# Two query products interleaved, fillers moved on TensorE, and an own PSUM bank for half of the last sum, in an eight-core chain of transformer blocks

## The chip, the cores and the metric

The kernel runs on the eight cores of one Trainium2 chip. Each core computes one batch element of eight, from its own input to its own output, and the cores exchange nothing. The metric is the device time of the slowest core in microseconds. The median of three runs of the kernel before is 369.05 us.

## What is computed

The input `x` is 256 tokens by 256 features for each core, and a context of 77 tokens by 192 features goes with it. Three transformer blocks are applied (L0, L1 and L3 of the reference), with another cross attention between the second and the third. All is in float32. Cut to what matters:

```python
def block(x, ctx):                       # three times, with other weights
    h = layernorm(x, ln1_g, ln1_b)
    x = attention(h, h, wq, wk, wv, wo) + bo + x        # 16 heads of 64
    h = layernorm(x, ln2_g, ln2_b)
    x = attention(h, ctx, wq2, wk2, wv2, wo2) + bo2 + x # 16 heads of 64, 77 keys
    h = layernorm(x, ln3_g, ln3_b)
    a, gate = split(h @ w1 + b1)                        # 1024 each
    return (a * gelu(gate)) @ w2 + b2 + x

def masked(x, ctx, mask):                # once, after the second block
    out = softmax(where(mask, (x@Wq)(ctx@Wk)^T / 16, -inf)) (ctx@Wv)   # 8 heads of 256
    return layernorm(out @ Wo + x) * gamma + beta
```

## The kernel before

**Phases.** The list `PHASES` names ten phases g = 0 to 9: self, cross and ff of block 0 and block 1 (g 0 to 5), the masked attention (g 6), and self, cross and ff of block 2 (g 7, 8, 9). Every engine has a function for each kind of phase (`pe_self`, `act_self`, `dve_self` and so on). The order of the instructions on each engine is written out by hand in these functions. Engines are held to each other by semaphore waits alone, and each engine takes its instructions strictly in the order written.

**Products.** Weights and activations are split into a high part (fp32r) and a low part, the rest. A product is three matmuls: high by high, and two with one low part. `product_early` (L274 to L288) writes first the two matmuls of each term that need only the high part of the activation (L279, L280), and then, in a second loop, the one that needs its low part (L286). A wait on a high or a low part stands in front of the first matmul that reads it. ScalarE (ACT) makes the high parts (`hTh`, `oTh`, `qkh`) and VectorE (DVE) the low ones (`hTl`, `oTl`, `qkl`).

**Layernorm between phases.** When the last product of a phase is done, DVE adds the sum in the PSUM bank A (`accum`) to the residual `X`, in two halves of 128 tokens (L1142). Then it takes statistics, GpSimd (POOL) the reciprocal root `rstd` (L1341), DVE normalises the first half of the tokens (`xhat[:, 0]`, L1086) and ACT the second (L807). `pe_turn_x` transposes `xhat` into two banks (L323), ACT and DVE make `hTh` and `hTl` of them, and the next phase's first product starts. In most phases TensorE (PE) works on context keys, context values or folds of the masked weights in this time. In front of phases 8 and 9 nothing is left to be done, and `pe_turn_x` issues `IDLE_PRODUCTS` instead: products of the identity with itself into bank M, whose result nobody reads (L310), 13 in each place.

**Cross attention.** `pe_cross` makes a query product for each of eight pairs of heads. The products for even pairs go to bank Q, those for odd pairs to bank M. ACT copies each into `qkT` (L933), and the scores of pair p wait for copy p (L559). The function starts with `query(0)`, `query(1)`, `scores(0)`, `query(2)`, `scores(1)`.

**Self attention.** `pe_self` goes over eight pairs of heads, p = 0 to 7. An iteration has the scores of pair p+1 (L436), the transposes of the two heads of pair p (`turn`, L451), the query and key product of pair p+2, one output product `o_project` (six matmuls into bank A), and `weigh(p)`, the probabilities by the values (L335). For p = 6 there is no query product left, and no output product is placed either; the iteration p = 7 has two output products, for pairs 5 and 6.

**Masked attention and early context.** Since phase 8's context product can be made at any time, phase 6 makes the keys and values of phase 8 (`EARLY_CONTEXT`) itself: `cross_keys` (L513) and `cross_values` (L529), the latter in four quarters for each half. They stand after the last `weigh` of phase 6. The first half of the values goes to bank S1, which is also the second bank of the transposes of `pe_turn_x` for phase 7, so that a wait on `v_copied` stands in front of these.

**The last phase.** `down(i)` adds six matmuls for each of eight tiles to the two halves of bank A. After `down(7)` DVE adds both halves to `X` (L1142), and SyncE stores each half with a DMA of its own.

Of the kernel before, what the change touches and what calls it, by code (L numbers as in the profile page):

```python
# [17 lines left out]
ALU = mybir.AluOpType  # L18
# [33 lines left out]
IDLE_PRODUCTS = {8: 13, 9: 13}  # L52
# [46 lines left out]
def build(nc, x_in, w_in, ctx_in, mask_in, ln_in, ffb_in, bias_in, mln_in, out):  # L99
# [55 lines left out]
    accum = bankA[:, :].rearrange("p (j d) -> p j d", j=JT)  # L155
    scorebank = [bankS[0], bankS[1], bankQ, bankO]
# [148 lines left out]
    def pe_turn_x(pe, g):  # L305
# [7 lines left out]
        for k in range(KT):  # L313
            for j in range(JT):
                if k == 0:
                    if masked:
                        pe.wait_ge(x_done, JT * (g - 1) + j + 1)
                    else:
                        pe.wait_ge((xhat_ready, xhat_by_act)[j], norms(g))
                if k == 1 and g + 1 == EARLY_CONTEXT:  # L320

                    pe.wait_ge(S["cross"]["v_copied"], 2 * PHASES[EARLY_CONTEXT][1] + 1)
                t = nc.tensor.transpose(turnbank(g)[k][:, j * P:(j + 1) * P], source[:, j, k * P:(k + 1) * P],  # L323
                                        ident[:, :])
                if j == JT - 1:
                    t.then_inc(xT_ready, 1)
# [25 lines left out]
    def pe_self(pe, g):  # L352
# [36 lines left out]
        def values(n):  # L389
            half, j = n // 2, n % 2  # L390
            if n == 0 and g == 0:
# [82 lines left out]
        for p in range(PAIRS):  # L474
# [12 lines left out]
            if p >= 1 and p != PAIRS - 2:  # L487
                o_project(pe, s, g, r, p - 1)
            weigh(p)
# [28 lines left out]
    def cross_valuebank(g, half):  # L518

        return bankS[1] if half == 0 else bankS[0] if g == EARLY_CONTEXT else bankA  # L520
# [13 lines left out]
    def pe_cross(pe, g):  # L534
        s, r = S["cross"], PHASES[g][1]

        def query(p):
# [6 lines left out]
            low = product_early(pe, terms, 1, *(hT_there(g) if p == 0 else ((), ())))  # L544
            low[-1].then_inc(s["q_ready"], 1)
# [33 lines left out]
        query(0)  # L579
        query(1)  # L580
# [95 lines left out]
    def pe_ff(pe, g):  # L676
# [23 lines left out]
        def down(i):  # L700
            if i % 4 == 0:
                arrive(pe, g, f"D{i // 4}")
            if i == 0:
# [3 lines left out]
            terms = [(accum[:, j, :], [f[:, i % 2, j * P:(j + 1) * P] for f in (qkh, qkl)], rhs, i == FFT - 1)  # L707
                     for j in range(JT)]
            product_early(pe, terms, 0, [(s["f_high"], FFT * r + i + 1)], [(s["f_split"], FFT * r + i + 1)],
                          starts=(0,) if i == 0 else ())[-1].then_inc(s["f_step"], 1)  # L710
# [12 lines left out]
    def pe_masked(pe, g):  # L723
# [52 lines left out]
        scores(2)  # L776
        for u in range(MPAIRS):
# [7 lines left out]
        cross_values(pe, EARLY_CONTEXT, 0)  # L785
# [351 lines left out]
    def dve_residual(dve, g, step, count):  # L1137
# [3 lines left out]
        for j in range(JT):  # L1141
            nc.vector.tensor_tensor(X[:, j, :], accum[:, j, :], X[:, j, :], ALU.add).then_inc(x_done, 1)  # L1142
# [416 lines left out]
```

## Time and profile before

| | |
|---|---|
| Runs | 368.93, 369.05 and 416.22 us |
| Profiled execution, slowest core | 368.74 us |
| Its span, first to last instruction (core 3) | 366.9 us |
| Spans of the eight cores | 365.2 to 366.9 us |
| Busy: PE, PE weight load, DVE, ACT, POOL | 355.3, 307.3, 238.9, 202.4, 190.0 us |
| Mean granted TensorE clock | 0.994 (core 3) to 1.000 |

A row of the timeline gives the start, the duration, the engine, the line of the kernel and the operation with what it writes and reads. The last bracket, where there is one, is how long the engine had been idle before and what it waited for. L numbers are lines of the kernel before. A matmul of the timeline is pipelined: 0.28 us is shown for one that takes the engine about 0.12 us. Float32 products that are not split appear as two records each, so that x26 are 13 identity products.

### The profile page before, as it was taken

The page shows a single profiled execution, that of the slowest core. Times are in us where ns is not written, and L with a number is a line of the kernel's source. Part 1 is how long each engine was busy: PE and PEld are TensorE (multiplying, and loading weights), DVE is VectorE, ACT ScalarE, POOL GpSimd, SP SyncE. Part 2 cuts the span into 40 slices and gives each one's busy share as a digit, 9 for nine tenths or more (in the row PEclk, how much of TensorE's full clock was granted, in tenths as well). Part 3 has the DMA queues.
Part 4 walks back from the last instruction along what each step waited for, and adds up shares of the span by engine and source line. Part 5 has one row for each costly group of instructions (what it writes and reads, how often), then busy time and mean ns, then how long its engine had stood idle before and what let it go on. Part 6 is the DMA issues. An engine that isn't in the chain of part 4 may idle for free.

```text
span 366.9 us, 7747 instructions; the slowest of 8 cores (365.2 to 366.9 us)
## 1 busy us (share of the span) xinstructions
PE 355.3 (97%) x2752; PEld 307.3 (84%) x2752; DVE 238.9 (65%) x555; ACT 202.4 (55%) x689; POOL 190.0 (52%) x129
## 2 busy tenths in 40 slices
PE   7999999999999999999999999999999999899896
PEld 6878888887999878888897999788778877787796
DVE  5889894576554479986476543166489995476553
ACT  3856772774544466664685443352457662574442
POOL 2389941997595899730883399901087061100200
PEclk9999999999999999999999999999999999899999
DMA  7887990358388287331552545560010000000000
GB/s 186 295 229 209 228 231 15 107 179 216 130 230 261 73 212 248 124 108 45 154 192 61 176 169 151 168 169 2 0 60 0 2 3 0 14 3 2 1 2 29
DMA packets 13864, 42.94 MB, mean 117 GB/s; under 512 B 2050, under 2 KB 3970, under 8 KB 13826
## 3 DMA queue, kind: packets, MB, share of 16 engines
q1 hardware_dynamic: 12672, 41.40, 39.2%
q10 hardware_dynamic: 1154, 1.05, 1.2%
q8 instruction: 22, 0.36, 0.4%
q14 instruction: 16, 0.13, 0.1%
HBM read 42.18 MB, written 0.26 MB: 116 GB/s over the span
## 4 chain that ended last, share of the span: by engine, by line
PE 85%; DVE 6%; ACT 3%; issue 3%; POOL 1%; DMA 1%; DVEq 0%; POOLq 0%; ACTq 0%
PE O_ps L335 8%; PE T L451 6%; PE A L279 5%; PE Q L286 4%; PE A L280 4%; PE A L286 4%; PE Q L279 4%; PE S L559 4%; PE Q L280 4%; PE S L436 3%; PE T L619 3%; PE S L645 2%; PE A L755 2%; PE S L529 2%; PE O_ps L513 1%
## 5 line engine op out<-in xcount | busy, mean ns | idle before, releaser
L1366 POOL TENSOR_TENSOR W<-stage,W 128x1024 fp32r<-128x1024 f32 x51 | 121.4, 2381 | 17.7 <-ACT W L794 8.9
L1364 POOL CAST W<-stage 128x1024 fp32r<-128x1024 f32 x49 | 50.8, 1037 | 34.6 <-PE A L286 18.8
L1341 POOL TENSOR_TENSOR rstd<-mv,halves 128x2 f32<-128x2 f32 x10 | 7.6, 760 | 100.8 <-DVE mv L1079 100.8
L976 ACT ACTIVATE S<-S,negmax 128x77 f32<-128x77 f32 x104 | 31.2, 304 | 12.4 <-DVE negmax L1220 10.2
L279 PE MATMUL Q<-hTh,W 128*128 128x256 f32 x128 | 35.5, 308 | 0.5 <-ACT hTh L814 0.5
L872 ACT ACTIVATE S<-S,negmax 128x256 f32<-128x256 f32 x66 | 29.8, 455 | 5.1 <-DVE negmax L1150 5.1
L280 PE MATMUL Q<-hTh,W 128*128 128x256 f32 x128 | 32.2, 282 | 0.0
L794 ACT ACTIVATE probT<-T 128x512 f32<-128x512 f32 x24 | 14.4, 599 | 26.8 <-PE T L451 26.8
L794 ACT ACTIVATE oTh<-O_ps 128x256 fp32r<-128x256 f32 (+1 forms) x36 | 15.8, 440 | 22.8 <-PE O_ps L335 20.8
L451 PE MATMUL T<-ident,prob 128*128 128x128 f32 x192 | 27.4, 280 | 0.3
L335 PE MATMUL O_ps<-probT,V 128*64 128x256 f32 x192 | 27.0, 392 | 0.4 <-ACT probT L794 0.3
L279 PE MATMUL A<-W,oTh 128*128 128x256 f32 x96 | 26.8, 301 | 0.5 <-ACT oTh L794 0.5
L279 PEld LDWEIGHTS Q<-hTh,W 128*128 128x128 f32 x128 | 24.4, 191 | 1.2 <-issue 0.7
L280 PE MATMUL A<-W,oTh 128*128 128x256 f32 x96 | 25.0, 282 | 0.0
L451 PEld LDWEIGHTS T<-ident,prob 128*128 128x128 f32 x192 | 20.6, 141 | 5.0 <-DVE prob L1166 1.4
L280 PEld LDWEIGHTS Q<-hTh,W 128*128 128x128 f32 x128 | 24.5, 191 | 0.0
L286 PE MATMUL Q<-hTl,W 128*128 128x256 f32 x128 | 23.0, 288 | 1.0 <-DVE hTl L1064 1.0
L1166 DVE TENSOR_TENSOR prob<-S,rsum 128x512 f32<-128x512 f32 x33 | 22.8, 691 | 1.1
L1064 DVE TENSOR_TENSOR oTl<-O_ps,oTh 128x256 fp32r<-128x256 f32 (+1 forms) x36 | 17.4, 484 | 8.4 <-ACT oTh L794 8.4
L1220 DVE TENSOR_REDUCE negmax<-S 128x4 f32<-128x308 f32 x24 | 11.4, 474 | 16.7 <-PE S L559 16.6
L1150 DVE TENSOR_REDUCE negmax<-S 128x2 f32<-128x512 f32 x33 | 21.7, 681 | 0.7 <-PE S L436 0.7
L976 ACT ACTIVATION_READ_ACCUMULATOR S<-S,negmax 128x1 f32 x104 | 22.0, 212 | 0.0
(240 smaller groups left out, 1008.6 us busy)
## 6 DMA issues: line engine op xcount, KB each, us to landing
stage<-w_in SPq DMA_DIRECT2D x54, 512.0 KB, 5.5
W<-w_in SPq DMA_DIRECT2D x20, 384.0 KB, 7.3
W<-w_in SPq DMA_DIRECT2D x8, 512.0 KB, 5.9
bias<-bias_in ACTq DMA_DIRECT2D x7, 128.0 KB, 3.7
bias<-bias_in SPq DMA_DIRECT2D x2, 128.0 KB, 4.5
mln<-mln_in SPq DMA_DIRECT2D x2, 128.0 KB, 4.8
out<-X SPq DMA_DIRECT2D x2, 128.0 KB, 1.8
X<-x_in SPq DMA_DIRECT2D x1, 128.0 KB, 3.0
```

Of the source, the lines that this page charges most:

```text
L279: nc.tensor.matmul(o, lhs[0], rhs[0], start=(n in starts), stop=False, skip_group_check=True)
L280: nc.tensor.matmul(o, *((lhs[1], rhs[0]) if late else (lhs[0], rhs[1])), start=False, stop=False, skip_group_check=True)
L286: low_passes.append(nc.tensor.matmul(o, *((lhs[0], rhs[1]) if late else (lhs[1], rhs[0])), start=False, stop=last, skip_group_check=True))
L335: m = nc.tensor.matmul(bank[hh * DH:(hh + 1) * DH, at:at + SEQ], v[:, 2 * p + hh, :], probT[0:keys, heads[hh][0], heads[hh][1] + k * SEQ:h ...
L451: t = nc.tensor.transpose(bankT[h % 2][:, k * SEQ + j * P:k * SEQ + (j + 1) * P], prob[:, h % 2, j * SEQ + k * P:j * SEQ + (k + 1) * P], i ...
L794: return nc.scalar.activation(o, i, ACT.Copy)
L872: e = nc.scalar.activation(bank[:, j * SEQ:(j + 1) * SEQ], bank[:, j * SEQ:(j + 1) * SEQ], ACT.Exp, bias=negmax[:, hh, j:j + 1], accum_out ...
L976: e = nc.scalar.activation(scores, scores, ACT.Exp, bias=negmax[:, u, i:i + 1], accum_out=sums[:, u, i:i + 1])
L1150: nc.vector.tensor_reduce(negmax[:, h % 2, 0:JT], headbank[h % 3][:, :].rearrange("p (j k) -> p j k", j=JT), AX.X, ALU.max, negate=True).t ...
L1166: nc.vector.tensor_tensor(prob[:, h % 2, :].rearrange("p (j k) -> p j k", j=JT), headbank[h % 3][:, :].rearrange("p (j k) -> p j k", j=JT) ...
L1364: nc.gpsimd.tensor_copy(high(i), staged(i)).then_inc(pool_high, 1)
L1366: nc.gpsimd.tensor_tensor(low(i), staged(i), high(i).bitcast(F32), ALU.subtract).then_inc(pool_split, 1)
```

## The change

Five things are changed. (1) `pe_cross` makes the first two query products in one call: the eight matmuls on high parts of both, then the four on low parts. (2) In phase 7 alone, `o_project` of pair 4 moves from p = 5 to p = 6. (3) In phase 6, one quarter of the first half of phase 8's values moves from the end of the phase to a place in front of the first `turn`. This half now goes to bank T0, and the wait on `v_copied` moves from the transposes to the first value product of phase 7, which writes T0 next. (4) 17 identity products stand where 13 stood. (5) In phase 9 the second half of the sum is made in bank O_ps, and in the last `down` the three products of the first half, including the one on low parts, come before those of the second. DVE's first residual addition waits for the first half alone.

```diff
-IDLE_PRODUCTS = {8: 13, 9: 13}
+IDLE_PRODUCTS = {8: 17, 9: 17}
...
+    def down_sum(g, j):
+
+        return bankO[:, 0:DM] if g == len(PHASES) - 1 and j == 1 else accum[:, j, :]
...
-                if k == 1 and g + 1 == EARLY_CONTEXT:
-
-                    pe.wait_ge(S["cross"]["v_copied"], 2 * PHASES[EARLY_CONTEXT][1] + 1)
...
+            if n == 0 and g + 1 == EARLY_CONTEXT:
+
+                pe.wait_ge(S["cross"]["v_copied"], 2 * r + 1)
...
-            if p >= 1 and p != PAIRS - 2:
+            if p >= 1 and p < PAIRS - 3 or p == PAIRS - 1:
                 o_project(pe, s, g, r, p - 1)
+            elif p == (PAIRS - 2 if g + 1 == EARLY_CONTEXT else PAIRS - 3):
+
+                o_project(pe, s, g, r, PAIRS - 4)
...
-        return bankS[1] if half == 0 else bankS[0] if g == EARLY_CONTEXT else bankA
+        if g == EARLY_CONTEXT:
+            return (bankT[0], bankS[0])[half]
+        return (bankS[1], bankA)[half]
...
+        def first_queries():
+
+            arrive(pe, g, "Q0")
+            after(pe, s["q_copied"], PAIRS * r)
+            terms = [(query_bank(p), w_tile(g, "Q0", k * 512 + p * P, P), hT[k], k == KT - 1)
+                     for p in range(2) for k in range(KT)]
+            low = product_early(pe, terms, 1, *hT_there(g), starts=(0, KT))
+            for p in range(2):
+                low[KT * p + KT - 1].then_inc(s["q_ready"], 1)
...
-        query(0)
-        query(1)
+        first_queries()
...
+            if (g, i) == (len(PHASES) - 1, FFT - 1):
+
+                for j in range(JT):
+                    product_early(pe, terms[j:j + 1], 0, there[0:1], there[1:2], starts=())[-1].then_inc(s["f_step"], 1)
+                return
...
+        pe.wait_ge(fold_done, MPAIRS * 3 + 3)
+        cross_values(pe, EARLY_CONTEXT, 0, (0,))
         for u in range(MPAIRS):
             turn(u)
...
-        cross_values(pe, EARLY_CONTEXT, 0)
+        cross_values(pe, EARLY_CONTEXT, 0, (1, 2, 3))
...
         for j in range(JT):
-            nc.vector.tensor_tensor(X[:, j, :], accum[:, j, :], X[:, j, :], ALU.add).then_inc(x_done, 1)
+            if j == 1 and g == len(PHASES) - 1:
+                dve.wait_ge(step, count + 1)
+            nc.vector.tensor_tensor(X[:, j, :], down_sum(g, j), X[:, j, :], ALU.add).then_inc(x_done, 1)
```

Three places of TensorE's order follow. Line numbers differ between the two kernels, since the change adds lines. The first is the head of phase 8: M<-ident are the identity products, T<-ident,xhat the transposes, Q and M the first two query products, and S<-kT,qkT the first scores. Before:

```order
L310 MATMUL M<-ident 128x128 x13
L323 MATMUL T<-ident,xhat 128x128 x4
L279 MATMUL Q<-hTh,W 128x256
L280 MATMUL Q<-hTh,W 128x256
L279 MATMUL Q<-hTh,W 128x256
L280 MATMUL Q<-hTh,W 128x256
L286 MATMUL Q<-hTl,W 128x256 x2
L279 MATMUL M<-hTh,W 128x256
L280 MATMUL M<-hTh,W 128x256
L279 MATMUL M<-hTh,W 128x256
L280 MATMUL M<-hTh,W 128x256
L286 MATMUL M<-hTl,W 128x256 x2
```

The same place of the changed kernel, up to the first scores:

```order
L315 MATMUL M<-ident 128x128 x17
L325 MATMUL T<-ident,xhat 128x128 x4
L284 MATMUL Q<-hTh,W 128x256
L285 MATMUL Q<-hTh,W 128x256
L284 MATMUL Q<-hTh,W 128x256
L285 MATMUL Q<-hTh,W 128x256
L284 MATMUL M<-hTh,W 128x256
L285 MATMUL M<-hTh,W 128x256
L284 MATMUL M<-hTh,W 128x256
L285 MATMUL M<-hTh,W 128x256
L291 MATMUL Q<-hTl,W 128x256 x2
L291 MATMUL M<-hTl,W 128x256 x2
```

The two low products of Q now stand behind the four high ones of M, so that only two products are left between the last low product of Q and the first scores, where there were six. Phases 1 and 4 have the same, without identity products.

The second place is on TensorE in phase 6: S, Q and O_ps from mkT are the scores, M<-ident,prob and T<-ident,prob the transposes of the probabilities, A<-V,probT the weighing, and the rows from ctx and W the context keys and values of phase 8. Before:

```order
L735 MATMUL Q<-mkT,xhat 128x156 x4
L619 MATMUL M<-ident,prob 77x128 x4
...
L755 MATMUL A<-V,probT 128x256 x8
L513 MATMUL Q<-ctx,W 128x78 x8
L529 MATMUL S<-W,ctx 77x256 x4
L513 MATMUL O_ps<-ctx,W 128x78 x8
L529 MATMUL S<-W,ctx 77x256 x2
L323 MATMUL M<-ident,xhat 128x128 x2
```

The same place of the changed kernel:

```order
L759 MATMUL Q<-mkT,xhat 128x156 x4
L539 MATMUL T<-W,ctx 77x256
L637 MATMUL M<-ident,prob 77x128 x4
...
L779 MATMUL A<-V,probT 128x256 x8
L521 MATMUL Q<-ctx,W 128x78 x8
L539 MATMUL T<-W,ctx 77x256 x3
L521 MATMUL O_ps<-ctx,W 128x78 x8
L539 MATMUL S<-W,ctx 77x256 x2
L325 MATMUL M<-ident,xhat 128x128 x2
```

One product of the four moved up in front of the first transposes of probabilities; the keys of the second half (O_ps) have one product less ahead of them.

The third place is on TensorE at p = 6 of phase 7: the second half of the last scores (M and S from qkl), the transposes T, and the weighing into O_ps. Before:

```order
L436 MATMUL M<-qkl,qkh 128x256
L436 MATMUL S<-qkl,qkh 128x256
L451 MATMUL T<-ident,prob 128x128 x8
L335 MATMUL O_ps<-probT,V 64x256 x4
L451 MATMUL T<-ident,prob 128x128 x4
```

The same place of the changed kernel:

```order
L441 MATMUL M<-qkl,qkh 128x256
L441 MATMUL S<-qkl,qkh 128x256
L456 MATMUL T<-ident,prob 128x128 x8
L284 MATMUL A<-W,oTh 128x256
L285 MATMUL A<-W,oTh 128x256
L284 MATMUL A<-W,oTh 128x256
L285 MATMUL A<-W,oTh 128x256
L291 MATMUL A<-W,oTl 128x256 x2
L337 MATMUL O_ps<-probT,V 64x256 x4
L456 MATMUL T<-ident,prob 128x128 x4
```

The six products of the output stand between the transposes and the weighing; they are gone from in front of the weighing of p = 5, one iteration earlier.

## Rows read from the trace of the kernel before

**Rows 1.** The page: busy time by engine, and the chain that ended last

```profile
PE 355.3 (97%) x2752; PEld 307.3 (84%) x2752; DVE 238.9 (65%) x555; ACT 202.4 (55%) x689; POOL 190.0 (52%) x129
...
PE 85%; DVE 6%; ACT 3%; issue 3%; POOL 1%; DMA 1%; DVEq 0%; POOLq 0%; ACTq 0%
```

**Rows 2.** Spans and granted clock of the cores

```profile
core 0: 366.2 us, clock 0.999
...
core 3: 366.9 us, clock 0.994
```

**Rows 3.** Waits of PE, core 3: total us, times, longest us

```profile
PE Q L286 <- DVE hTl L1064: 1.0, 3, 0.4
```

**Rows 4.** Timeline of phase 6 and the head of phase 7, core 3

```profile
240.82 0.66 PE L619 MATMUL M<-ident,prob 128*77 128x128 f32 x4 [0.54 <-DVE prob L1261]
...
252.36 1.89 PE L529 MATMUL S<-W,ctx 96*77 96x256 f32 x8
...
256.03 0.86 ACT L794 ACTIVATE kT<-O_ps 64x312 f32<-64x312 f32 x2 [1.15 <-PE O_ps L513]
256.39 0.41 DVE L1086 TENSOR_SCALAR xhat<-X,mv,rstd 128x256 f32<-128x256 f32 x1 [0.58 <-POOL rstd L1341]
...
256.92 0.51 ACT L807 ACTIVATE xhat<-xhat,rstd 128x256 f32<-128x256 f32 x1
257.48 0.33 PE L323 MATMUL M<-ident,xhat 128*128 128x128 f32 x1 [0.29 <-ACT xhat L807]
```

**Rows 5.** Timeline of p = 6 and the start of p = 7 of phase 7, core 3

```profile
299.09 0.69 DVE L1166 TENSOR_TENSOR prob<-S,rsum 128x512 f32<-128x512 f32 x1
...
301.24 1.79 PE L335 MATMUL O_ps<-probT,V 128*64 128x256 f32 x8 [0.34 <-ACT probT L794]
...
301.95 0.62 PEld L335 LDWEIGHTS O_ps<-probT,V 128*64 128x64 f32 x6 [0.56 <-DVE probT L1174]
...
302.98 0.42 PEld L451 LDWEIGHTS T<-ident,prob 128*128 128x128 f32 x4 [0.41 <-DVE prob L1166]
```

**Rows 6.** Timeline of the head of phase 8, core 1

```profile
307.72 3.07 PE L310 MATMUL M<-ident 128*128 128x128 f32 x26
...
311.12 0.70 PE L323 MATMUL T<-ident,xhat 128*128 128x128 f32 x4 [0.34 <-DVE xhat L1086]
...
313.50 0.72 PE L286 MATMUL Q<-hTl,W 128*128 128x256 f32 x2 [0.43 <-DVE hTl L1064]
...
314.25 0.39 ACT L933 ACTIVATE qkT<-Q 128x256 f32<-128x256 f32 x1 [1.27 <-PE Q L286]
...
314.78 0.77 PE L559 MATMUL S<-kT,qkT 128*128 128x156 f32 x4
```

**Rows 7.** Timeline of the head of phase 9, core 1

```profile
339.85 3.07 PE L310 MATMUL M<-ident 128*128 128x128 f32 x26
...
343.12 0.51 ACT L807 ACTIVATE xhat<-xhat,rstd 128x256 f32<-128x256 f32 x1 [2.79 <-POOL rstd L1341]
343.26 0.76 PE L323 MATMUL M<-ident,xhat 128*128 128x128 f32 x2 [0.34 <-DVE xhat L1086]
```

**Rows 8.** Timeline of the last products and additions, core 3

```profile
362.80 0.42 DVE L1064 TENSOR_TENSOR qkl<-S,qkh 128x256 fp32r<-128x256 f32 x1 [0.70 <-ACT qkh L794]
...
363.39 0.40 PE L286 MATMUL A<-W,qkl 128*128 128x256 f32 x2
363.83 0.76 DVE L1142 TENSOR_TENSOR X<-A,X 128x256 f32<-128x256 f32 x2 [0.61 <-PE A L286]
```

**Rows 9.** The chain that ended last at the end, core 3: start us, us

```profile
363.20 0.12 PE A L280
```

**Rows 10.** Timeline of core 3: the identity products of phases 8 and 9

```profile
307.94 3.07 PE L310 MATMUL M<-ident 128*128 128x128 f32 x26
...
341.28 3.07 PE L310 MATMUL M<-ident 128*128 128x128 f32 x26
```

**Rows 11.** Windows of core 3: window us, PE busy, PEclk, DMA

```profile
315.00:316.00 1.00, 1.00 (x6) 0.50 0.00 0
```

More of the change, by code:

```diff
@@ L543, in query @@
                      for k in range(KT)]
-            low = product_early(pe, terms, 1, *(hT_there(g) if p == 0 else ((), ())))
-            low[-1].then_inc(s["q_ready"], 1)
+            product_early(pe, terms, 1, (), ())[-1].then_inc(s["q_ready"], 1)
+        def first_queries():
[6 more added lines that the diff above has]
+                low[KT * p + KT - 1].then_inc(s["q_ready"], 1)
         def scores(p):
@@ L706, in down @@
             rhs = w_tile(g, f"D{i // 4}", (i % 4) * DM, DM)
-            terms = [(accum[:, j, :], [f[:, i % 2, j * P:(j + 1) * P] for f in (qkh, qkl)], rhs, i == FFT - 1)
+            terms = [(down_sum(g, j), [f[:, i % 2, j * P:(j + 1) * P] for f in (qkh, qkl)], rhs, i == FFT - 1)
                      for j in range(JT)]
-            product_early(pe, terms, 0, [(s["f_high"], FFT * r + i + 1)], [(s["f_split"], FFT * r + i + 1)],
-                          starts=(0,) if i == 0 else ())[-1].then_inc(s["f_step"], 1)
+            there = (s["f_high"], FFT * r + i + 1), (s["f_split"], FFT * r + i + 1)
+            if (g, i) == (len(PHASES) - 1, FFT - 1):
+                for j in range(JT):
+                    product_early(pe, terms[j:j + 1], 0, there[0:1], there[1:2], starts=())[-1].then_inc(s["f_step"], 1)
+                return
+            product_early(pe, terms, 0, there[0:1], there[1:2],
+                          starts=() if i > 0 else (0, 1) if g == len(PHASES) - 1 else (0,))[-1].then_inc(s["f_step"], 1)
         up(0)
```

## The prediction, written before the changed kernel was run

> **What bounds the kernel now.** I read the page first [rows 1]. TensorE (PE) is busy for 355.3 of 366.9 us and has 85% of the chain that ended last. The reader is to see two things in it: PE is nearly always at work, so an edit can only gain where PE waits, and about 15% of the chain stands on DVE, ACT and issue, at places where PE's own work hides behind theirs. Then the cores [rows 2]: core 3 is the slowest with 366.9 us at a mean clock of 0.994, core 0 has 366.2 at 0.999. The windows of core 3 show the reason: the granted clock is 0.50 at 315 us [rows 11], the lower of the two levels, 1.2 GHz. From the identity products of phase 8 to those of phase 9 core 3 takes 341.28 - 307.94 = 33.34 us [rows 10], and core 1, with the same program, 339.85 - 307.72 = 32.13 us [rows 6, 7]. So the fall cost 1.21 us on that core. Last I read the timeline at each edited place, and asked which engine's end releases what follows.
>
> The sum is made against the profiled execution, 368.74 us, of which 366.9 are its span. The median of the three runs, 369.05, stands 0.3 above it.
>
> **The query products (three cross phases).** PE waits three times for `hTl` behind the four high products of Q, 1.0 us in all [rows 3]. Four high products of M, 0.12 us each [rows 9], now fill these waits of about 0.3 to 0.4. That looks like 1.0 us, but `scores(0)` needs `qkT` of pair 0, which ACT copies after Q's last low product. That low product waits for `hTl` and doesn't move. On core 1 ACT copies from 314.25 to 314.64, and the scores start at 314.78 [rows 6]. Ahead of them stood six products of M, now two. They can start at 314.64 plus the 0.05 that PE takes after an ACT end (256.92 + 0.51 to 257.48 [rows 4]), so at 314.69. The wait on `hTl` has become a wait on `qkT`, and the gain is 0.09 each: 3 x 0.09 = 0.27 us. Queued behind the new wait are query(2) and scores(1), which move with it. Bounds: 0 and 1.0.
>
> **The quarter of values in phase 6.** PE waits 0.54 us for the first probabilities [rows 4]. The four quarters take 1.89 us with the tail of the last, I take 0.43 each, so one fits. Its bank T0 and its weights are needed earlier than before; the last reader of T0 is a fold copy ahead of the scores, and the weights were asked for in phase 5, so I cost these waits at nothing. What stood behind is then 0.43 earlier at the end of the phase. Does anybody wait for it there? DVE's `xhat` (256.39 + 0.41) does not depend on it. But ACT's `xhat` starts at 256.92 only because ACT was copying keys from 256.03 to 256.89, and these keys had kept ACT waiting 1.15 us for PE [rows 4]. `rstd` was there when DVE began at 256.39. With keys 0.43 earlier ACT's copy ends at 256.46, its `xhat` is 0.43 to 0.46 earlier, and the transpose that waited for it until 257.48 too. Gain 0.43. If `rstd` or DVE binds instead, it is 0.
>
> **The output product in phase 7.** Its six matmuls are about 0.72 us [rows 9]. Where it goes PE has 0.34 and 0.56 of waiting in `weigh(6)` [rows 5], so nearly all of it is covered. But what ends these waits is DVE: its copy of the probabilities comes after a normalisation that starts at 299.09 and two maxima, and that start hangs on ACT's exponentials and on the last query product, both ahead of the moved product. So `weigh(6)` ends when it did. The transposes come up to 0.5 earlier, ACT can copy and begin the next exponentials about 0.2 earlier, but DVE's copy at its old place lets only some 0.14 through to the transpose that waits until 302.98 [rows 5]. I take 0.14, an estimate from these rows; bounds 0 and 0.72.
>
> **The identity products.** Thirteen take 3.07 us, 0.236 each, and PE then waits 0.34 for DVE's `xhat` [rows 6, 7]. Four more are 0.94, of which 0.34 is covered: the first transpose is late by up to 0.60. The 3.07 contains the tail of the last record (0.28 shown for 0.12 used), so I take 0.5 in phase 8. In phase 9 ACT's half of `xhat` ends only at 343.12 + 0.51 = 343.63, and its transpose could start at 343.68. The new start of the first transpose is 343.26 + 0.5 = 343.76, of the second 343.88. So 0.2 is lost there. Cost 0.7 us in all; bounds 0.3 and 1.2.
>
> **The last sum.** DVE's two additions take 0.76 us behind the last product, and one pass of this size 0.42 [rows 8]. The first now runs while PE finishes the second half in its own bank, which gives 0.34. Against it stands that the low product of the first half, now third of six, needs `qkl`, there at 362.80 + 0.42 = 363.22, where the fourth product went before at 363.27 or so. PE loses one product's time, 0.12. Gain 0.22, for the store of the second half starts at the second addition's end as before. Bounds 0 and 0.34.
>
> **Sum at full clock:** -0.27 - 0.43 - 0.14 + 0.70 - 0.22 = -0.36 us.
>
> **The clock.** On core 3 PE worked densely through the identity products, then waited 0.3 to 0.5 us each at `xhat`, `hTh` and `hTl`, and then the clock fell. On core 1 the same waits passed without a fall [rows 6]. So this stretch is near the edge, and which side a core falls on is chance. At phase 9, where eight high products stand before the low ones and only two waits are left, neither core fell. The change adds 0.94 us of products here, takes away the 0.34 and the 0.43, and brings a wait of about 0.5 before the scores. I expect the fall to become rare. Then core 3 would end at 366.9 - 1.21 = 365.7, and core 0, which started late, is the slowest at 366.2. That is -0.7, and with -0.36 the forecast is 368.74 - 0.7 - 0.36 = 367.7 us.
>
> The Trainium skill has a rule that speaks against it ("TensorE: Matmul & The Clock Gate", section "Why this matters for your kernels"): drops in the middle of a kernel come from long idle gaps between matmul bursts, and it is these that one should avoid. By it the fall had nothing to do with the short waits, the four products buy nothing, and the time is 368.4. The trace speaks against the rule here: no wait ahead of the fall is longer than 0.6 us.
>
> **The rivals.**
> - *The fall stays.* Some core still drops in phase 8, as core 3 does now. For it: PE still waits 0.5 at `hTh` and newly before the scores. Then only the sum counts: 368.74 - 0.36 = 368.4. Chance 0.27.
> - *The short waits are not its cause,* and more products do nothing to the clock. Against it: the clock fell right behind them. The same 368.4, chance 0.05.
> - *The moved output product pays in full*, because PE and not DVE bounds p = 6. For it: PE is 97% busy. Against it: the three waits in [rows 5]. 0.58 more: 367.1. Chance 0.07.
> - *Slower than before:* one more fall of the clock on the slowest core, in phase 9 or behind the new wait before the scores. It costs 1.21, against 0.36 gained: 369.6. It decides from the first additional fall on, since one costs more than the whole sum gives. For it: `hTh` and `qkT` waits now follow each other closely. Chance 0.08.
> - *The fills are off the path:* quarter, output product and queries give nothing, since DVE and ACT bind at all three. That takes 0.84 back, with the fall gone 368.5. The rows of the quarter speak against it. Chance 0.05.
>
> **How the numbers follow.** The forecast has 0.48 and its own range is 367.2 to 368.2. Reaching to both sides: down to 367.1 for the paying output product, and to 366.9 should the identity products cost only 0.3 of the 0.7 and the queries somewhat more; up to 368.4 and 368.5 for the rivals, and to 368.9 with the 0.3 by which other runs of the same kernel stand above the profiled one. So 366.9 to 369.0, which leaves out the slower rival and some of the others' upper ends. Over 2%, about what a measurement of this kernel can tell from no change, would be under 361.7 or over 376.4. No term reaches that: even the three upper bounds of gain give 1.0 + 0.43 + 0.72, and six falls of the clock would be needed for slower. Faster by over 2% has 0.01, slower 0.01, within 2% 0.98.
>
> **What would show it.** Right: in phase 8 no wait at `hTl` but one of some 0.5 before the first scores with ACT's `qkT` as releaser; no wait at `xhat` before the transposes, and DVE's `hTh` 0.5 later behind the last addition than before; the transpose of ACT's `xhat` in phase 7 starting about 0.4 earlier after the last `weigh`; `weigh(6)` still waiting for DVE's copy; the last addition 0.2 nearer to the last product; no clock of 0.50 at 315 us on any core. Wrong: a 0.50 window on a core in phase 8, a wait at T0 in phase 6, or the chain from phase 7 to phase 8 shorter by more than 0.3.

## The result, and the profile after

| | before | after |
|---|---|---|
| Median | 369.02 us (368.37 to 416.22, 12 runs) | 367.63 us (367.41 to 368.27, 12 runs) |
| Ratio after to before | | 0.9965, 95% interval 0.9956 to 0.9974 |
| Profiled execution, slowest core | 368.74 us | 368.1 us |
| Its span | 366.9 us (core 3) | 366.3 us (core 5) |

Runs that a slower die had disturbed, such as the 416.22, are left out of every ratio here. The kernel is 1.39 us faster, 0.35%. The forecast was 367.7. The total came out right, in part by luck: four of its five terms at full clock were too large, and the clock gave more than was forecast, as the sections below show.

The page of the changed kernel, first busy time by engine, then the chain that ended last:

```profile
PE 353.8 (97%) x2768; PEld 305.8 (83%) x2768; DVE 239.0 (65%) x555; ACT 202.3 (55%) x689; POOL 190.0 (52%) x129
...
PE 85%; DVE 5%; ACT 3%; DMA 3%; issue 3%; POOL 1%; SPq 1%; DVEq 0%; POOLq 0%
```

Against [rows 1] PE has 16 records more, eight identity products of two records each, and still 1.5 us less busy time. The two pages are of different cores, and core 3 of [rows 1] had a stretch at half clock [rows 11]. The cores:

```profile
core 1: 365.7 us, clock 1.000
...
core 5: 366.3 us, clock 1.000
```

All eight have 0.998 or more in this execution, where [rows 2] shows one of the two that had 0.994 and 0.995. Of the 104 cores in all recorded executions of the changed kernel on this chip 4 have 0.995, so the falls became rare and did not vanish. The slowest is now core 5, only because it began late: its first addition to `X` ended at 61.81 us, core 1's at 61.46.

**Stages.** DVE's last addition to `X` in a phase is a good marker, and from one to the next every core at full clock takes the same time within 0.04 us. So single terms can be read to some hundredths, far below what the totals show. The table has medians over the cores at full clock; g is the phase that ends a stage.

| Stage, us | g=1 | 2 | 3 | 4 | 5 | 6 | 7 | 8 | 9 |
|---|---|---|---|---|---|---|---|---|---|
| before | 32.67 | 24.55 | 55.39 | 32.67 | 24.66 | 20.54 | 57.32 | 32.12 | 22.35 |
| after | 32.67 | 24.55 | 55.39 | 32.67 | 24.65 | 20.54 | 56.87 | 32.41 | 22.24 |

(The addition that ends phase 0 is the start; g=6 ends at the masked phase's addition.) The changed kernel gains 0.45 in the stage of phases 6 and 7, loses 0.29 in that of phase 8, gains 0.11 in the last: -0.27 us at full clock. Cores 3 and 5 of the profile before took 33.34 and 33.35 us in phase 8, about 1.22 more than the others. No core of the profile after did.

The waits of PE, core 5 of the changed kernel (total us, times, longest us):

```profile
PE S L578 <- ACT qkT L960: 1.0, 3, 0.3
PE M L325 <- DVE xhat L1113: 0.7, 2, 0.4
```

The wait on `hTl` of [rows 3], 1.0 us in three pieces, is gone, and a wait on `qkT` of 1.0 us in three pieces is there instead. The head of phase 8, core 1 of the changed kernel, beside [rows 6]:

```profile
307.83 3.96 PE L315 MATMUL M<-ident 128*128 128x128 f32 x34
...
311.63 0.60 PE L325 MATMUL T<-ident,xhat 128*128 128x128 f32 x4
312.05 0.56 ACT L841 ACTIVATE hTh<-T,lnT 128x256 fp32r<-128x256 f32 x1 [0.71 <-PE T L325]
...
313.89 0.71 PE L291 MATMUL Q<-hTl,W 128*128 128x256 f32 x2
...
314.65 0.38 ACT L960 ACTIVATE qkT<-Q 128x256 f32<-128x256 f32 x1 [1.26 <-PE Q L291]
...
315.17 0.77 PE L578 MATMUL S<-kT,qkT 128*128 128x156 f32 x4 [0.33 <-ACT qkT L960]
```

The identity products end behind the layernorm now: the transposes wait for nothing. What that costs is read at ACT, which copies `hTh` as soon as the transpose of its own half of `xhat` is done. Core 1 before:

```profile
310.71 0.51 ACT L807 ACTIVATE xhat<-xhat,rstd 128x256 f32<-128x256 f32 x1 [3.87 <-POOL rstd L1341]
...
311.64 0.56 ACT L814 ACTIVATE hTh<-T,lnT 128x256 fp32r<-128x256 f32 x1 [0.42 <-PE T L323]
```

and core 1 of the changed kernel:

```profile
310.82 0.51 ACT L834 ACTIVATE xhat<-xhat,rstd 128x256 f32<-128x256 f32 x1 [3.86 <-POOL rstd L1370]
```

From the end of ACT's `xhat` to the start of `hTh` there were 311.64 - 311.22 = 0.42 us, and now there are 312.05 - 311.33 = 0.72: 0.30 more. The scores start 315.17 - 315.03 = 0.14 us behind the end of ACT's copy, as they did before (314.78 - 314.64).

The end of phase 6, core 3 of the changed kernel, beside [rows 4]:

```profile
250.30 0.76 DVE L1350 TENSOR_TENSOR X<-A,X 128x256 f32<-128x256 f32 x2 [2.70 <-PE A L779]
...
255.09 0.86 ACT L821 ACTIVATE kT<-O_ps 64x312 f32<-64x312 f32 x2 [1.15 <-PE O_ps L521]
255.88 0.41 DVE L1113 TENSOR_SCALAR xhat<-X,mv,rstd 128x256 f32<-128x256 f32 x1 [0.58 <-POOL rstd L1370]
255.97 0.51 ACT L834 ACTIVATE xhat<-xhat,rstd 128x256 f32<-128x256 f32 x1
...
256.35 0.52 PE L325 MATMUL M<-ident,xhat 128*128 128x128 f32 x2 [0.43 <-DVE xhat L1113]
...
256.90 0.56 ACT L841 ACTIVATE hTh<-M,lnT 128x256 fp32r<-128x256 f32 x1 [0.42 <-PE M L325]
```

Core 3 before, for the two ends of this stretch:

```profile
250.81 0.76 DVE L1321 TENSOR_TENSOR X<-A,X 128x256 f32<-128x256 f32 x2 [2.70 <-PE A L755]
...
257.84 0.56 ACT L814 ACTIVATE hTh<-M,lnT 128x256 fp32r<-128x256 f32 x1 [0.42 <-PE M L323]
```

In the changed kernel the first transpose waits for DVE's `xhat`; the second, in the same row, stands behind ACT's, which ends at 255.97 + 0.51 = 256.48, and ACT's `hTh` follows 0.42 later. In phase 7 at p = 6, core 3, PE still waits as in [rows 5]:

```profile
301.01 0.62 PEld L337 LDWEIGHTS O_ps<-probT,V 128*64 128x64 f32 x6 [0.57 <-DVE probT L1203]
...
302.01 0.42 PEld L456 LDWEIGHTS T<-ident,prob 128*128 128x128 f32 x4 [0.38 <-DVE prob L1195]
```

And the last sum, core 1, beside [rows 8]:

```profile
361.76 0.42 DVE L1091 TENSOR_TENSOR qkl<-S,qkh 128x256 fp32r<-128x256 f32 x1 [0.70 <-ACT qkh L821]
...
361.81 0.36 PE L284 MATMUL A<-W,qkh 128*128 128x256 f32 x1
...
362.24 0.38 PE L291 MATMUL A<-W,qkl 128*128 128x256 f32 x1
...
362.46 0.28 PE L284 MATMUL O_ps<-W,qkh 128*128 128x256 f32 x1
...
362.66 0.42 DVE L1171 TENSOR_TENSOR X<-A,X 128x256 f32<-128x256 f32 x1 [0.48 <-PE A L291]
...
363.01 0.42 DVE L1171 TENSOR_TENSOR X<-O_ps,X 128x256 f32<-128x256 f32 x1
```

From the first product of the last `down` to the end of the last addition these are 363.43 - 361.81 = 1.62 us. Before, on core 3, the first product of the last `down` started at 362.84, and 364.59 - 362.84 = 1.75.

So the profiles leave two questions. Are the terms of the sum those of the edits? And did the four more identity products keep the clock up, or the shorter waits, or was it chance?

### The profile page after: what moved, and what is told of

The parts are those of the page before. It is cut to its first block, busy times and chain, and to the rows that moved or that the text cites. A ratio compares the mean times of both kernels' runs of the same rounds, so it can differ in the third digit from the quotient of the medians.

```text
span 366.3 us, 7781 instructions; the slowest of 8 cores (364.8 to 366.3 us)
## 1 busy us (share of the span) xinstructions
PE 353.8 (97%) x2768; PEld 305.8 (83%) x2768; DVE 239.0 (65%) x555; ACT 202.3 (55%) x689; POOL 190.0 (52%) x129
## 4 chain that ended last, share of the span: by engine, by line
PE 85%; DVE 5%; ACT 3%; DMA 3%; issue 3%; POOL 1%; SPq 1%; DVEq 0%; POOLq 0%
PE O_ps L337 9%; PE T L456 6%; PE A L284 5%; PE Q L291 4%; PE A L291 4%; PE A L285 4%; PE Q L284 4%; PE Q L285 4%; PE S L578 4%; PE S L441 3%; DMA stage<-w_in 3%; PE T L637 3%; PE S L663 3%; PE M L315 2%; PE A L779 2%
## 5 line engine op out<-in xcount | busy, mean ns | idle before, releaser
L284 PEld LDWEIGHTS A<-W,oTh 128*128 128x128 f32 x96 | 18.1, 189 | 3.9 <-issue 2.3
```

Of the source, the lines that this page charges most:

```text
L284: nc.tensor.matmul(o, lhs[0], rhs[0], start=(n in starts), stop=False, skip_group_check=True)
```

## The experiments

They ran in three groups, each on another chip and each with its own runs of the kernel before, whose medians were 373.51, 375.64 and 370.58 us. All three chips had stretches at a granted clock of 0.81 early in the kernel, which the first chip had not (see the last section). They lengthen the stages of phases 2, 3, 5 and 6 by up to 2.6 us and make the totals noisy. They don't touch phases 7 to 9, so the stages there decide. "A fall" is a stage of phase 8 or 9 that is at least 0.6 us longer than on the undisturbed cores.

**17 products alone.**

```diff
-IDLE_PRODUCTS = {8: 13, 9: 13}
+IDLE_PRODUCTS = {8: 17, 9: 17}
```

> The kernel before with 17 identity products in place of 13 at phases 8 and 9 and nothing else. Theory (clock): most of the 1.39 us that the change gained is the clock of TensorE that no longer falls in phase 8, and the four more products are what keeps it up. They cost about 0.3 us of TensorE time on an undisturbed core (0.30 in phase 8, 0.01 in phase 9, from the trace of after) and take the falls of 1.21 us away, so the time is about 0.7 to 0.9 us below before, with no window at granted clock 0.50 in phase 8. Rival (fills): the gain is that of the moved products, the identity products only cost: 0.3 us above before. The step of the prediction as it was written (0.7 us of cost, falls gone) gives 0.7 - 0.7 = no change.

373.54 us, ratio 1.0011 (0.9989 to 1.0033). The stages of phases 7, 8 and 9 are 57.32, 32.41 and 22.35: phase 8 costs 0.29 and phase 9 nothing. No fall in 16 stages. The expected gain of 0.7 to 0.9 us in the median did not come, and the interval reaches from 0.4 below to 1.2 above, so that this total tells neither theory from the other.

**The changed kernel with 13.**

```diff
-IDLE_PRODUCTS = {8: 17, 9: 17}
+IDLE_PRODUCTS = {8: 13, 9: 13}
```

> The changed kernel with 13 identity products again, the other four edits kept. Theory (clock): full-clock gain of the other edits 0.43 (quarter) + 0.13 (last sum) + 0.03 (output product) + 0.0 (queries) = 0.6 us, but falls in phase 8 stay: about 0.6 us below before, 0.8 above the changed kernel. Rival (the eight high products together fill the wait at hTl and that keeps the clock up): no falls, and 0.3 us below the changed kernel, so 1.7 below before.

372.75 us, ratio 0.9976 (0.9947 to 1.0004). Stages: 56.87, 32.12, 22.22. The other edits give their 0.45 and 0.12 without the four more products, and again no fall in the profile, where the theory had expected some.

**The queries alone.**

```diff
-        query(0)
-        query(1)
+        first_queries()
```

> The kernel before with the first two query products' high matmuls together, nothing else. Theory: on every core without a fall nothing is gained, since the first scores already waited for ACT's copy of the query in the kernel before (scores 0.14 us behind the copy's end in both kernels); from the transposes of phase 1 to those of phase 2 it takes 32.27 us as before. Prediction's step: 0.09 us in each of three phases, 0.27 in all. Rival: it keeps the clock up in phase 8 and gains 0.7 us or more.

373.34 us, ratio 0.9991 (0.9965 to 1.0017). The three stages that hold the edit, phases 1, 4 and 8, are undisturbed, and at 32.67, 32.67 and 32.12 they show no change. Core 4 of this kernel:

```profile
314.87 0.71 PE L286 MATMUL Q<-hTl,W 128*128 128x256 f32 x2
...
315.62 0.38 ACT L941 ACTIVATE qkT<-Q 128x256 f32<-128x256 f32 x1 [1.27 <-PE Q L286]
...
316.15 0.77 PE L568 MATMUL S<-kT,qkT 128*128 128x156 f32 x4 [0.33 <-ACT qkT L941]
```

**No identity products in the changed kernel.**

```diff
-IDLE_PRODUCTS = {8: 17, 9: 17}
+IDLE_PRODUCTS = {}
```

> The changed kernel without any identity products in front of phases 8 and 9, which are needed for no result. Theory (clock): without them TensorE waits some 3.5 us in each place and the clock falls on all cores, in phases 8 and 9 both; at 1.21 us for a fall, less the 0.3 us that the products delay, 2 x 1.21 - 0.3 = 2.1 us above the changed kernel or more, if a fall after an empty stretch lasts longer. Rival (the products only cost): 0.3 us below the changed kernel.

375.5 us, ratio 1.004 (1.0012 to 1.0068). The clock falls on all eight cores in both phases: stages of 32.73 to 33.64 and 23.87 to 24.48 us. The two together are 1.95 to 3.46 us longer than the 32.41 and 22.24 of the changed kernel, where 2.1 or more were expected. First PE's wait on core 0, then its windows (window us, width, busy us of PE, PEld, DVE, ACT and POOL, PEclk, DMA share, GB/s):

```profile
316.27 1.12 PE L325 MATMUL T<-ident,xhat 128*128 128x128 f32 x4 [3.25 <-DVE xhat L1113]
```

```profile
313.00:316.00 3.00, 0.02 (x1) 0.00 (x0) 2.26 (x8) 0.14 (x1) 0.77 (x1) 0.98 0.00 0
316.00:317.00 1.00, 0.73 (x4) 0.72 (x4) 0.21 (x1) 0.37 (x2) 0.42 (x1) 0.50 0.00 0
```

**17 products alone, and 13 in the changed kernel, a second time**, the same edits as the first two, on another chip.

> Kernel before with 17 identity products instead of 13 in front of phases 8 and 9, nothing else; a second look, since in the first one the clock also fell earlier in the kernel and hid the falls of phase 8. Stage from the end of the last addition to X of phase 7 to that of phase 8: 32.41 us on every core at full clock (32.12 before), phase 9 22.35 (as before). Theory A (17 products keep the clock up by themselves): no core shows a stage of 33.3 us, and the median is 0.5 to 1.1 us below the kernel before. Theory B (the shorter waits of the other edits, or chance, kept the clock up in the changed kernel): cores with about 33.6 us appear in some executions as with 13 products, and the median is 0.1 to 0.4 us above the kernel before.

> The changed kernel with 13 identity products again instead of 17 in both places; a second look on other executions. Phase 8 stage 32.11 us and phase 9 22.23 on cores at full clock. Theory A (the 17 products matter): one to three cores of an execution show a phase 8 stage of 33.3 us, clock 0.994 to 0.995, and the median is only 0.4 to 0.8 us below the kernel before. Theory B (they do not): no such core, the median about 1.6 us below the kernel before and 0.3 below the changed kernel.

375.1 us, ratio 0.9987 (0.9978 to 0.9997), and 374.17 us, ratio 0.996 (0.9946 to 0.9973). Stages 57.32, 32.41, 22.36 and 56.88, 32.12, 22.24, and no fall in either profile. The first is 0.54 us below the kernel before although its stages say that it loses 0.29, about as theory A expected. The second is 1.47 below, where its stages give 0.57: that is what theory B expected. The count of falls on this chip, below, shows why both can be.

**The last products in another order.** The edit, in the changed kernel, with o0, o1 for the two halves:

```diff
-                for j in range(JT):
-                    product_early(pe, terms[j:j + 1], 0, there[0:1], there[1:2], starts=())[-1].then_inc(s["f_step"], 1)
+                (o0, lhs0, _, _), (o1, lhs1, _, _) = terms
+                pe.wait_ge(*there[0])
+                for n, (o, lhs, w_, stop) in enumerate(((o0, lhs0[0], rhs[0], False), (o0, lhs0[0], rhs[1], False),
+                                                        (o1, lhs1[0], rhs[0], False), (o0, lhs0[1], rhs[0], True),
+                                                        (o1, lhs1[0], rhs[1], False), (o1, lhs1[1], rhs[0], True))):
+                    if n == 3:
+                        pe.wait_ge(*there[1])
...
```

> The changed kernel, with the last down product in another order: both high products of the first half, one high product of the second half, then the low product of the first half, then the rest of the second half. With it one more product stands before the wait on the low part qkl, and the first half is complete before the second's high products are. If the stall of 0.33 us between the two halves is only TensorE's order, the last addition to X ends 0.1 to 0.2 us earlier than in the changed kernel (phase 9 stage 22.05 to 22.15 instead of 22.24 us). If the low part's arrival and DVE's two additions of 0.42 us are the bound, the stage stays within 0.05 us of 22.24. Total: at most 0.2 us below the changed kernel.

374.35 us, ratio 0.9963 (0.9951 to 0.9976). The last stage is 22.21 to 22.23 instead of 22.24 us. Core 2 of this kernel:

```profile
364.67 0.42 DVE L1099 TENSOR_TENSOR qkl<-S,qkh 128x256 fp32r<-128x256 f32 x1 [0.70 <-ACT qkh L829]
...
365.15 0.39 PE L737 MATMUL A<-W,qkl 128*128 128x256 f32 x1
...
365.57 0.42 DVE L1179 TENSOR_TENSOR X<-A,X 128x256 f32<-128x256 f32 x1 [0.48 <-PE A L737]
...
365.92 0.41 DVE L1179 TENSOR_TENSOR X<-O_ps,X 128x256 f32<-128x256 f32 x1
```

The first addition starts 0.90 us behind the start of DVE's `qkl`, and so it does in the changed kernel (362.66 - 361.76). The second follows at 0.35. PE's order has next to no part in it (0.02 us): the chain is `qkl`, one low product, two additions.

**The output product alone.**

```diff
-            if p >= 1 and p != PAIRS - 2:
+            if p >= 1 and p < PAIRS - 3 or p == PAIRS - 1:
                 o_project(pe, s, g, r, p - 1)
+            elif p == (PAIRS - 2 if g + 1 == EARLY_CONTEXT else PAIRS - 3):
+
+                o_project(pe, s, g, r, PAIRS - 4)
```

> Kernel before with only the output product of pair 4 moved into the iteration p = 6 of the self attention phases (and in the last one, p = 7 as before), nothing else. My reading of the two profiles is a gain of 0.02 to 0.04 us, since weigh(6) still waits for the low part of the probabilities. So the stages of the self attention phases (55.39 us for phase 2 to 3, 57.32 for phase 6 to 7) stay within 0.05 us: 57.28 to 57.32. The prediction had 0.14 us for it: 57.18. A gain in full would be 0.7 us: 56.6.

375.32 us, ratio 0.9992 (0.9978 to 1.0006). In this edit, as in the changed kernel, only phase 7's product moves. Its stage is 57.28 to 57.31 against 57.32: 0.02 us. Then 0.43 of the 0.45 is the quarter's with its bank and its wait, by subtraction: that edit did not run alone, but the rows of phase 6 show the same 0.43 (below).

**15 products in front of phase 8, and the changed kernel beside it.**

```diff
-IDLE_PRODUCTS = {8: 17, 9: 17}
+IDLE_PRODUCTS = {8: 15, 9: 17}
```

> The changed kernel with 15 identity products in front of phase 8 instead of 17, and 17 in front of phase 9 as in the changed kernel. If the price of 0.29 us in phase 8 is only the end of the last identity product, which with 13 lay about 0.6 us ahead of the layernorm's end, then two products (0.46 us) still fit: phase 8 stage 32.11 to 32.17 us, phase 9 22.24, so 0.25 to 0.30 us less than the changed kernel at full clock. If the products cost by their number (0.07 us each in the mean of the four), the stage is 32.26.

> The changed kernel again, beside the one with 15 products on the same chip. Stages 32.67, 24.55, 55.39, 56.87, 32.41 and 22.24 us wherever the clock is full. Total 0.25 to 0.3 us above the one with 15 products, if neither shows a stage of 33.3 us.

369.70 us, ratio 0.9973 (0.9957 to 0.9989), and 370.02 us, ratio 0.9981 (0.9962 to 0.9999). Phase 8's stage is 32.12 with 15 and 32.40 with 17. Core 1 with 15 products:

```profile
308.89 3.51 PE L315 MATMUL M<-ident 128*128 128x128 f32 x30
...
311.83 0.41 DVE L1113 TENSOR_SCALAR xhat<-X,mv,rstd 128x256 f32<-128x256 f32 x1 [0.59 <-POOL rstd L1370]
...
312.30 0.70 PE L325 MATMUL T<-ident,xhat 128*128 128x128 f32 x4
```

Core 1 with 17, on the same chip:

```profile
309.88 3.96 PE L315 MATMUL M<-ident 128*128 128x128 f32 x34
...
312.82 0.41 DVE L1113 TENSOR_SCALAR xhat<-X,mv,rstd 128x256 f32<-128x256 f32 x1 [0.59 <-POOL rstd L1370]
...
313.68 0.60 PE L325 MATMUL T<-ident,xhat 128*128 128x128 f32 x4
```

With 15 the transposes start 312.30 - 312.24 = 0.06 us behind the end of `xhat`, with 17 it is 313.68 - 313.23 = 0.45. No fall in either profile. The one with 15 is the faster of the two: 0.32 us below the changed kernel in the medians, and 0.28 in phase 8's stage. The intervals of the two ratios overlap; the stages don't.

**Nine products, in the changed kernel and in the kernel before.**

```diff
-IDLE_PRODUCTS = {8: 17, 9: 17}
+IDLE_PRODUCTS = {8: 9, 9: 9}
```

> The changed kernel with 9 identity products in both places. Theory A (the clock falls where the layernorm leaves TensorE unoccupied for long enough, and 13 stood near the edge): it falls on some or all of the cores, fewer than the eight of eight with none, stages of phase 8 of 32.7 to 33.4 us there. If no core falls, 13 is not near the edge on this chip, and the two falls in the kernel before have another cause.

> The kernel before with 9 identity products in both places. Theory B (the changed kernel's other edits, which take waits from the stretch ahead of the identity products and behind them, keep the clock up): it falls on more cores than the changed kernel with 9 does, by two of eight or more. Theory A (only the number of identity products counts): it falls on as many, give or take one. Phase 8 stage without a fall 32.1 us, phase 9 22.35.

370.79 us, ratio 1.0002 (0.9981 to 1.0024), and 371.57 us, ratio 1.0031 (1.0011 to 1.005). The clock falls on some cores only. In the profile of the changed kernel with nine it does in 1 of 8 stages of phase 8 and in 4 of 8 of phase 9, in the kernel before with nine in 2 and in 6. Core 0 in the head of phase 9 of each is telling. The kernel before with nine products, a wait and then windows:

```profile
345.43 0.75 PE L323 MATMUL M<-ident,xhat 128*128 128x128 f32 x2 [1.24 <-DVE xhat L1086]
```

```profile
346.00:347.00 1.00, 0.47 (x4) 0.26 (x3) 0.55 (x2) 0.56 (x1) 1.00 (x1) 1.00 0.00 0
347.00:348.00 1.00, 1.00 (x8) 1.00 (x8) 0.85 (x3) 0.54 (x1) 0.01 (x1) 0.81 0.00 0
348.00:349.00 1.00, 1.00 (x6) 1.00 (x6) 0.35 (x2) 0.00 (x0) 0.00 (x0) 0.50 0.00 0
```

The changed kernel with nine, the same:

```profile
345.43 0.75 PE L325 MATMUL M<-ident,xhat 128*128 128x128 f32 x2 [1.24 <-DVE xhat L1113]
```

```profile
347.00:348.00 1.00, 1.00 (x8) 0.90 (x8) 0.85 (x3) 0.54 (x1) 0.01 (x1) 1.00 0.00 0
348.00:349.00 1.00, 1.00 (x8) 0.89 (x8) 0.35 (x2) 0.17 (x1) 0.00 (x0) 1.00 0.00 0
```

The same products at the same microsecond behind the same wait of 1.24 us: on one the clock falls between 347 and 348 us, on the other it stays. It falls while PE is already at work again, behind a stretch with little work. What makes the difference I did not find in the trace. The falls of phase 9 begin 4.3 to 5.0 us behind the last addition of phase 8, on cores whose waits at `xhat` (1.24) and `hTh` (0.53) are the same to 0.01 us, so no one instruction brings them on.

**How often it falls.** From the profiles, falls by stage (eight cores each), and, from the executions compared on the last chip, how many of cores 0 to 3 had a mean clock below 0.990. There 0.991 and 0.992 are the rule, and in the profiled executions each fall took about 0.005 off; cores 4 to 7 are left out, since a second stretch at 0.81 blurs them.

| Identity products | phase 8 | phase 9 | last chip, cores 0 to 3 |
|---|---|---|---|
| 0 | 8 of 8 | 8 of 8 | |
| 9, before | 2 of 8 | 6 of 8 | 36 of 40 |
| 9, changed | 1 of 8 | 4 of 8 | 22 of 36 |
| 13 (before, and four experiments) | 2 of 40 | 0 of 40 | 28 of 140 |
| 15 | 0 of 8 | (17 there) | 0 of 48 |
| 17 (changed twice, and three experiments) | 0 of 40 | 0 of 48 | 2 of 44 |

So more products mean fewer falls, within each kernel: 36 of 40 with nine and 28 of 140 with 13 in the kernel before, 22 of 36 with nine and 0 of 48 and 2 of 44 with 15 and 17 in the changed one. But the step from 13 to 17 is not isolated here, since the other edits come with it, and with nine products the changed kernel falls less often than the kernel before.

The middle chip isolates it. There a mean clock of 0.970 is the rule on cores 4 to 7, and some have 0.965 or less; these have spans of 373.8 us in the kernel before (median), the others 372.5, which is the size of a fall. Counted over the executions compared:

| Kernel, products | cores 4 to 7 at 0.965 or less | median us |
|---|---|---|
| before, 13 | 26 of 84 | 375.64 |
| output product alone, 13 | 13 of 48 | 375.32 |
| 17 products alone | 1 of 48 | 375.1 |
| changed, 13 | 0 of 24 | 374.17 |
| changed with the last products reordered, 17 | 1 of 24 | 374.35 |

The four more products alone end nearly all falls, and so do the other four edits alone, with 13 products. One of the two would have been enough on that chip. Which of the other edits does it is open; the output product alone does not. The price of the falls can be read too, as the difference of the medians less that of the stages: -0.83 us for the products alone (-0.54 - 0.29), -0.90 for the other edits alone (-1.47 + 0.57), and -0.30 for the output product alone, each good to about 0.5 us by the intervals.

Since the slowest of eight cores sets the time, a fifth of the cores is much: if the cores fell independently, some core would in 1 - 0.8^8 = 83% of the executions of the last chip. That is an estimate, but for cores 0 to 3 it can be held against the count: 1 - 0.8^4 = 59%, and 22 of 35 executions (63%) have such a core.

## Why the prediction was right and where it was wrong

**The queries, -0.27: wrong, 0.00.** The failed step is "They can start at 314.64 plus the 0.05 that PE takes after an ACT end". The 0.05 was read at a transpose. From ACT's copy to the scores 0.14 pass, in both kernels. So the scores already started as early as the copy lets them, and the products of M ahead of them had filled that time, with no wait shown. The stage with the edit alone is 32.67 and 32.12 as before. The other half of the step was right: the wait on `hTl` became one on `qkT`, 1.0 us each.

**The quarter, -0.43: right.** On core 3 it was 257.84 - 250.81 = 7.03 us from the start of phase 6's additions to ACT's `hTh` before, and 256.90 - 250.30 = 6.60 after. It went by the way that was forecast, through ACT: keys earlier, so ACT's `xhat` earlier. A second quarter would gain next to nothing by that way: `rstd`, for which DVE's `xhat` at 255.88 waited, is now there only 0.1 ahead of ACT's `xhat` at 255.97.

**The output product, -0.14: mis-sized, 0.02.** Right that DVE's copy ends `weigh(6)`. But the step "ACT can copy and begin the next exponentials about 0.2 earlier" did not lead to the next transpose. From that wait to the next transposes there are 302.01 - 301.01 = 1.00 us, and before 302.98 - 301.95 = 1.03. By these rows the weighing itself, behind the copy, sets the time of the transposes; their own wait is put down to DVE's `prob`, but `prob` ended at 301.75, by the timeline.

**The identity products, +0.7: mis-sized, 0.29 in phase 8 and 0.00 in phase 9.** Four more take 3.96 - 3.07 = 0.89. In phase 8 the step set the price at the first transpose. But ACT's `hTh` waits for the second, which with 13 products stands behind ACT's own `xhat` at any rate. The rows at ACT give 0.30 for what is left and the stage 0.29, so 0.60 was covered where I counted 0.44. In phase 9 the step saw this, but took 0.2 for what is left; there all of the 0.89 fits: 22.35 with 13 and with 17. The experiment with 15 shows the cover's edge: two of the four cost nothing.

**The last sum, -0.22: mis-sized, -0.11 to -0.13.** I had PE lose 0.12, "one product's time". The low product waits for `qkl` until 362.24 and the next starts at 362.46. The reordered kernel shows that this order is not what binds. The first addition can't come before `qkl` and one low product, 0.90 us behind the start of `qkl`, and before the change both additions came at 1.03 ([rows 8]: 363.83 - 362.80). So 0.13 is all that the separate bank could bring.

**Sum at full clock:** forecast -0.36, measured 0.00 - 0.43 - 0.02 + 0.29 - 0.11 = -0.27. The errors cancelled: gains overrated by 0.50 and the loss by 0.41.

**The clock, -0.7: right in kind, and larger in the medians.** The profiled execution went from 368.74 to 368.1, 0.4 above the forecast, since there a late core set the end. In the medians -1.39 was measured, of which -0.27 is the sum. The remaining -1.1 is about one fall of 1.22 us, present in the slowest core of most executions before and of few after. On that chip the split is inferred, since the kernel before has one profile there. On the middle chip it was counted: the falls ended, and 0.8 to 0.9 us went with them. On the last chip the medians differ by 0.56 in all. The step credited two things together, more products and fewer waits. The counts show that either was enough on the middle chip, so the four more products, which cost 0.29 us in phase 8, may not have been needed beside the rest. And that 367.63 stands 0.07 from the forecast is luck in part: the forecast starts from a profiled execution 0.28 below the median, its sum took 0.09 too much, and its clock term some 0.4 too little.

The rule of the Trainium skill that spoke against it ("TensorE: Matmul & The Clock Gate", section "Why this matters for your kernels"), that drops come from long idle gaps between bursts, holds at one end: without identity products PE waits 3.25 us and all 16 stages fall. It is not the limit: in phase 9 with nine products, behind waits of 1.24 and 0.53 us, 10 of 16 fell, and in phase 8 of the kernel before, behind waits of 0.34, 0.53 and 0.43 on both cores that fell, 2 of 8. The measurement decides, and the rival that rested on the rule falls.

**The other rivals.** The slower one did not happen: no fall in the profile, and 4 of 104 cores over all executions. The product that pays in full is excluded by 0.02, and "fills off the path" is true of two of the three fills, but not of the quarter.

## What to carry to other kernels

Cut a kernel into stages between markers that each core passes, here the residual additions, and compare core by core. That read 0.02 us where totals of 370 us moved by several times that from chip to chip. A wait that a fill removes is worth only what the next release lets through: follow it to the instruction that the following engine waits for, and take the latency from the same pair of engines and the same operand. Products that only keep the clock up are free as long as they end with the work that they cover; 15 here gave the clock of 17 at the price of 13. And when two parts of a change may both cure the same thing, run each without the other: here each was enough.

## What the runs showed of the hardware that I had not expected

On the three later chips the granted clock was 0.81 early in the kernel, at full load, in the kernel before as in the changed one. The changed kernel with 13 products, first core 0 and then core 2, in one execution (columns as above):

```profile
110.00:120.00 10.00, 10.00 (x78) 10.00 (x77) 3.17 (x7) 3.47 (x9) 7.13 (x5) 0.81 0.90 280
225.00:235.00 10.00, 10.00 (x71) 9.49 (x71) 3.78 (x9) 3.36 (x8) 9.46 (x7) 0.81 0.44 144
```

```profile
110.00:120.00 10.00, 10.00 (x77) 10.00 (x77) 3.81 (x11) 3.95 (x8) 4.62 (x3) 0.81 0.67 205
225.00:235.00 10.00, 10.00 (x68) 8.49 (x67) 3.06 (x8) 4.52 (x9) 9.46 (x7) 1.00 0.57 157
```

Cores 0 and 1 had it in the later stretch and lost 1.4 to 1.5 us in the stage of phase 5; cores 2 and 3 of the same die had not (26.17 and 26.01 us against 24.63 and 24.63). The Trainium skill describes such a third level, a current limit under dense matmuls on several cores ("TensorE: Matmul & The Clock Gate", section "Part 1: The HAM clock gate (the "warmup" mystery)"), as one that takes the whole die. The level agrees, 0.81; the extent does not here, where a pair of cores had it and its neighbours had not. On the first chip the same program ran at 1.00 in these stretches, so times of different chips can't be compared within about 2%: the kernel before has medians from 369.02 to 375.64 us.

And the clock can fall to 0.50 when PE is fully busy again, behind waits none of which is longer than 1.24 us (in phase 8 of the kernel before none longer than 0.53), and two executions with the same times and waits need not agree on it.
